# A recurrence with side work: fixed table of steps, half-precision history, and keys ahead of queries

## The diff under test

- The formulas give way to tables: PLAN names the step of each piece of each chunk, and VEC_GAP, VEC_REST, ACT_REST and PE_REST how many parts of the second half's chain an engine does in each step. The last part comes in step 85; the chain is cut into smaller parts on VectorE (one instruction a part, where it was two).
- The first FFN matmul reads the history of h in the two half-precision parts that the recurrence makes anyway, now kept for all steps (`h_off`, `h_low`), and w1 in two such parts (three products for one). The single-precision copy `hist`, one VectorE instruction a step, is gone. GpSimd splits w1 after ScalarE has scaled it.
- Ahead of the recurrence, keys are scaled, split and turned before queries; ScalarE copies the turned keys and VectorE the turned queries; the values `vaug` are made after the copies; a group's first scores wait for its own copies rather than for all.
- FFN pieces start at step 204 and spread over seven steps rather than six, with the gelu in two steps.

```diff
@@ placement
-        PAIR_EVERY = (7, 7, 7, 7, 5, 6, 6, 6)
-        CHUNK_FROM = {1: 0, 2: 18, 3: 40, 4: 72, 5: 94, 6: 119, 7: 144}
-        FFN_FROM = free_steps[CHUNK_FROM[7] + values_end(7)] + 3
-        FFN_EVERY = 6
+        PLAN = {
...
+            4: dict(co=87, ct=88, qk=(89, 90), qz=(91, 92), kt=92, vp=(96, 97), vb=(98, 99), sc=(98, 99, 100, 101, 103, 104, 107, 108),
...
+                    pv=(185, 186, 187, 192, 197, 198, 199, 200), nm=201, to=202, ot=203),
+        }
+        FFN_STEPS = [204, 209, 214, 224, 230, 236, 242, 248]
+        VEC_GAP = "00010011111110011110110111011000000000001111000000000000000011100000000001001110000100"
+        VEC_REST = "23232433031110211110020332333200000300003033000002020202000033100000232220003320232322"
+        ACT_REST = "00000000000000000001001000000000000010020000030030303030000000000000001200120001000000"
+        PE_REST = "00000000000000000000000000000000000000000000101212121200111200002223000000000000000000"
+        def go_on(chain, table, t):
+            for _ in range(int(table[t]) if t < len(table) else 0):
+                next(chain)
@@ GpSimd
+            nc.gpsimd.tensor_copy(w1_parts[:, 0], w1s[:]).then_inc(w1_ready, 1)
+            pool.wait_ge(w1_ready, 2)
+            nc.gpsimd.tensor_tensor(w1_parts[:, 1], w1s[:], w1_parts[:, 0], ALU.subtract).then_inc(w1_ready, 1)
@@ VectorE, before the scores
-            for a in (0, 1):
+            for a in (1, 0):
...
+            V.tensor_tensor(k_pair[:, :, 1:SLOTS:2, :], ...).then_inc(k_low, 1)
+            V.tensor_tensor(q_pair[:, :, 2:SLOTS, :], ...).then_inc(q_low, 1)
+            for g in range(NG):
+                vec.wait_ge(q_turned, g + 1)
+                V.tensor_copy(qS[:, g, :], bank[:, NG + g, :].bitcast(F16)).then_inc(qT_ready, 1)
             V.tensor_tensor(vaug[:]..., ALU.mult).then_inc(vaug_ready, 1)
...
-            for g in range(NG):
-                vec.wait_ge(k_turned, g + 1)
-                V.tensor_copy(kS[:, g, :], bank[:, g, :].bitcast(F16)).then_inc(kT_ready, 1)
@@ VectorE, a step
-                rest.go(t, 1)
+                go_on(second, VEC_GAP, t)
                 vec.wait_ge(th_act, t + 1)
-                V.tensor_tensor(h_off[:, k, :, 2], h_fac[:, k, :, 2], h_fac[:, k, :, 1], ALU.mult).then_inc(h_ready, 1)
+                V.tensor_tensor(h_off[:, t, :, 2], h_fac[:, k, :, 2], h_fac[:, k, :, 1], ALU.mult).then_inc(h_ready, 1)
...
-                V.tensor_tensor(hist[:, t, :], h_fac[:, k, :, 2], h_fac[:, k, :, 1], ALU.mult).then_inc(hist_ready, 1)
...
-                rest.go(t, 3 if jobs == 0 else 2)
+                go_on(second, VEC_REST, t)
@@ TensorE, scores
+                if k == 0 and bp == 0:
+                    pe.wait_ge(kT_ready, max(g + 1, 2 * min(w, 1) + 2))
+                    pe.wait_ge(qT_ready, g + 1)
...
-            pe.wait_ge(kT_ready, NG)
-            pe.wait_ge(qT_ready, NG)
-            pe.wait_ge(vaug_ready, 1)
@@ TensorE, first FFN matmul
-                    ins = T.matmul(bank[:, c % 2, f * P + a:f * P + z], w1s[:, f * P:(f + 1) * P],
-                                   hist[:, ...].rearrange("p t b -> p (t b)"), start=True, stop=True)
+                    for i, (w, h) in enumerate(((0, h_off), (1, h_off), (0, h_low))):
+                        ins = T.matmul(bank[:, c % 2, f * P + a:f * P + z], w1_parts[:, w, f * P:(f + 1) * P],
+                                       h[:, ...].rearrange("p t b -> p (t b)"), start=(i == 0), stop=(i == 2))
```

More of the change, by code:

```diff
@@ L316, in adaln_attention_lstm_ffn @@
         hb_ready = sem("hb_ready")
-        hist_ready = sem("hist_ready")
+        h_consts = sem("h_consts")
+        w1_ready = sem("w1_ready")
         gates_mm = sem("gates_mm")
@@ L381, in bank_free @@
             return m - 3 if c > 4 or u >= 4 else 0
-        PAIR_EVERY = (7, 7, 7, 7, 5, 6, 6, 6)
[L384 to L403, removed]
+        def values_of(c):
+            if c < 4:
+                return [(g, 0, c + 1) for g in range(NG)]
+            cut = (c + 2) // 2
+            return [(g, *part) for g in range(NG) for part in ((0, cut), (cut, c + 1))]
+        PLAN = {
+            0: dict(co=0, ct=1, qk=(2, 2), qz=(3, 4), kt=5, vp=(6, 7), vb=(8, 9), sc=(), mx=(), ex=(11, 12, 13, 14, 15, 16, 17, 18), tn=(), pv=(), nm=20, to=21, ot=22),
+            1: dict(co=0, ct=1, qk=(2, 3), qz=(4, 5), kt=5, vp=(6, 7), vb=(8, 8), sc=(8, 9, 13, 14), mx=(10, 11, 15, 16),
+                    ex=(11, 11, 12, 12, 16, 16, 17, 17), tn=(12, 12, 13, 13, 17, 17, 18, 18), pv=(15, 15, 18, 19), nm=20, to=21, ot=22),
+            2: dict(co=10, ct=13, qk=(16, 16), qz=(18, 19), kt=20, vp=(22, 23), vb=(30, 30), sc=(24, 25, 34, 35), mx=(31, 32, 36, 37),
+                    ex=(32, 32, 33, 33, 37, 37, 38, 38), tn=(33, 33, 34, 34, 38, 38, 39, 39), pv=(36, 37, 39, 40), nm=41, to=42, ot=43),
+            3: dict(co=32, ct=34, qk=(38, 38), qz=(40, 41), kt=41, vp=(43, 45), vb=(46, 46), sc=(54, 55, 68, 69), mx=(56, 57, 73, 74),
+                    ex=(57, 58, 59, 60, 76, 77, 78, 79), tn=(58, 59, 62, 63, 79, 85, 86, 87), pv=(70, 71, 86, 88), nm=89, to=90, ot=91),
+            4: dict(co=87, ct=88, qk=(89, 90), qz=(91, 92), kt=92, vp=(96, 97), vb=(98, 99), sc=(98, 99, 100, 101, 103, 104, 107, 108),
+                    mx=(100, 101, 104, 105, 108, 109, 110, 112),
+                    ex=(101, 101, 102, 102, 105, 105, 106, 106, 109, 109, 110, 110, 112, 112, 114, 114),
+                    tn=(102, 102, 103, 103, 106, 106, 107, 107, 111, 111, 113, 113, 114, 114, 115, 115),
+                    pv=(109, 110, 111, 112, 115, 116, 117, 118), nm=119, to=120, ot=121),
+            5: dict(co=100, ct=101, qk=(102, 103), qz=(104, 107), kt=107, vp=(113, 114), vb=(116, 117),
+                    sc=(112, 119, 120, 121, 123, 128, 129, 130), mx=(120, 121, 125, 126, 129, 130, 131, 132),
+                    ex=(121, 122, 122, 122, 126, 126, 127, 127, 130, 130, 131, 131, 134, 134, 136, 136),
+                    tn=(122, 123, 123, 124, 127, 127, 128, 128, 133, 133, 135, 135, 136, 136, 137, 137),
+                    pv=(131, 132, 133, 134, 137, 138, 139, 140), nm=141, to=142, ot=143),
+            6: dict(co=118, ct=119, qk=(122, 135), qz=(137, 138), kt=138, vp=(141, 143), vb=(144, 145),
+                    sc=(142, 144, 145, 146, 149, 150, 155, 160), mx=(146, 147, 152, 153, 158, 159, 161, 162),
+                    ex=(147, 147, 148, 148, 153, 153, 154, 154, 159, 159, 160, 160, 165, 165, 167, 167),
+                    tn=(148, 149, 150, 151, 154, 155, 156, 157, 163, 164, 165, 166, 167, 168, 169, 170),
+                    pv=(161, 162, 163, 164, 169, 170, 171, 172), nm=173, to=174, ot=175),
+            7: dict(co=147, ct=149, qk=(151, 152), qz=(155, 156), kt=156, vp=(165, 166), vb=(171, 172),
+                    sc=(167, 168, 173, 175, 178, 179, 183, 184), mx=(174, 175, 180, 181, 186, 187, 190, 191),
+                    ex=(175, 176, 176, 177, 181, 181, 182, 182, 187, 187, 188, 188, 191, 191, 195, 195),
+                    tn=(176, 177, 178, 179, 182, 183, 184, 185, 188, 189, 193, 194, 195, 196, 197, 198),
+                    pv=(185, 186, 187, 192, 197, 198, 199, 200), nm=201, to=202, ot=203),
+        }
@@ L406, in adaln_attention_lstm_ffn @@
         INPUTS_AT = {STEPS - 4: (0, 2), STEPS - 3: (2, 4), STEPS - 2: (4, 6), STEPS - 1: (6, 9)}
-        free_steps = [t for t in range(S) if t % STEPS not in INPUTS_AT]
-        free_of = {t: i for i, t in enumerate(free_steps)}
-        CHUNK_FROM = {1: 0, 2: 18, 3: 40, 4: 72, 5: 94, 6: 119, 7: 144}
         def attending(t):
[L412 to L416, removed]
@@ L419, in adaln_attention_lstm_ffn @@
[L419 to L422, removed]
-        FFN_FROM = free_steps[CHUNK_FROM[7] + values_end(7)] + 3
-        FFN_EVERY = 6
+            for c in range(1, CHUNKS):
+                if PLAN[c]["co"] <= t <= PLAN[c]["ot"]:
+                    yield c
@@ L426, in adaln_attention_lstm_ffn @@
         PIECES = [(c, 0, P) for c in range(CHUNKS - 1)] + [(CHUNKS - 1, 0, P - VP), (CHUNKS - 1, P - VP, P)]
         LAST = len(PIECES) - 1
-        FFN_STEPS = [FFN_FROM + FFN_EVERY * c for c in range(CHUNKS - 1)] + [S - VP // B]
         def feeding(t):
             for p, t0 in enumerate(FFN_STEPS):
-                if 0 <= t - t0 < 6:
+                if 0 <= t - t0 < 7:
                     yield p, t - t0
@@ L553, in _ @@
             nc.gpsimd.tensor_tensor(whb[:], wh[:], wha[:], ALU.subtract).then_inc(w_ready, 1)
+            pool.wait_ge(pv_mm, len(UNITS) // 2)
+            nc.gpsimd.memset(h_off[:, :, :, 0], -1.0).then_inc(h_consts, 1)
+            nc.gpsimd.memset(h_off[:, :, :, 1], 0.0).then_inc(h_consts, 1)
+            pool.wait_ge(w1_ready, 1)
+            nc.gpsimd.tensor_copy(w1_parts[:, 0], w1s[:]).then_inc(w1_ready, 1)
+            pool.wait_ge(w1_ready, 2)
+            nc.gpsimd.tensor_tensor(w1_parts[:, 1], w1s[:], w1_parts[:, 0], ALU.subtract).then_inc(w1_ready, 1)
         @block.scalar
@@ L617, in _ @@
```

(176 more changed lines are left out.)

53 lines of the change are left out of this document (20 added, 33 removed).

## The program it belongs to

```python
x = x + attn(cond(x, c))        # cond: hyperbolic attention block with FFN, 16 heads, adaLN
                                # attn: causal latent attention, 16 heads of 8
x = x + ffn(lstm(x, h0=c))      # lstm: 256 steps one after the other
# lstm step t:
a = x[:, t] @ Wx + b + h @ Wh   # i, f, o = sigmoid(...), g = tanh(...)
c = f * c + i * g
h = o * tanh(c)
# ffn
y = gelu(h_all @ w1 + b1) @ w2 + b2
```

## Where the time went without the edit

| what | before |
|---|---|
| median time | 602.72 us |
| profiled execution: its time, its span | 603.73 us, 601.6 us |
| busy: TensorE matmul, VectorE, ScalarE, GpSimd | 417.1, 380.2, 241.0, 20.5 us |
| first and last gate tanh (L799) | 156.4 us, 593.4 us |
| distance of gate tanhs late in the recurrence (590.18, 591.78, 593.38) | 1.60 us |
| granted TensorE clock, mean | 0.571 |

### Its profile

How to read it: one execution, slowest core, us unless ns; L and a number is a source line. 1 busy time by engine, 2 the same in 40 slices (tenths; PEclk the granted TensorE clock), 3 DMA queues, 4 the chain that set the end, 5 groups by cost and what they waited for, 6 DMA issues and landing times.

```text
span 601.6 us, 16120 instructions
## 1 busy us (share of the span) xinstructions
PE 417.1 (69%) x6237; PEld 320.7 (53%) x6237; DVE 380.2 (63%) x2221; ACT 241.0 (40%) x936; POOL 20.5 (3%) x31
## 2 busy tenths in 40 slices
PE   3353866678655986995457576767767684797996
PEld 2233644456544754874345454554555463676774
DVE  8889248367777656467755666667677766445442
ACT  1247866364334344234233343343343333333332
POOL 8021000000000000000000000000000000000000
PEclk9576886595555565555555555555555555556555
DMA  7400000000000000000000000000000000000000
GB/s 192 103 0 1 3 3 1 1 2 0 2 1 3 2 2 2 1 2 2 2 1 2 3 2 2 2 3 3 2 2 3 1 3 2 6 6 6 10 8 8
DMA packets 8968, 5.97 MB, mean 10 GB/s; under 512 B 2004, under 2 KB 8252, under 8 KB 8892
## 3 DMA queue, kind: packets, MB, share of 16 engines
q1 hardware_dynamic: 7708, 4.03, 2.7%
q10 hardware_dynamic: 1184, 0.92, 0.5%
HBM read 4.42 MB, written 0.52 MB: 8 GB/s over the span
## 4 chain that ended last, share of the span: by engine, by line
PE 39%; DVE 35%; ACT 19%; issue 6%; DMA 1%; ACTq 0%; DVEq 0%
PE bank L1727 15%; ACT h_fac L801 7%; DVE h_off L1356 6%; DVE pr L1349 5%; ACT gates L799 5%; PE bank L1554 5%; DVE gates L1352 4%; DVE h_fac L1350 3%; DVE mx L1289 2%; PE bank L1456 2%; PE bank L1627 2%; ACT ta L788 1%; PE bank L1623 1%; PE bank L1592 1%; PE bank L1529 1%
## 5 line engine op out<-in xcount | busy, mean ns | idle before, releaser
L1727 PE MATMUL bank<-h_off,wha 128*128 128x4 f16 x1020 | 69.0, 172 | 117.7 <-DVE h_off L1356 112.8
L1727 PEld LDWEIGHTS bank<-h_off,wha 128*128 128x128 f16 x1020 | 51.7, 109 | 172.6 <-DVE h_off L1356 168.9
L799 ACT ACTIVATE gates<-bank 128x16 f32<-128x16 f32 x256 | 47.2, 184 | 165.5 <-PE bank L1727 164.7
L801 ACT ACTIVATE h_fac<-gates 128x4 f32<-128x4 f32 x256 | 53.1, 207 | 113.4 <-DVE gates L1352 113.4
L1349 DVE SCALAR_TENSOR_TENSOR pr<-gates 128x8 f32<-128x8 f32 x256 | 42.4, 166 | 87.6 <-ACT gates L799 86.1
L1356 DVE TENSOR_TENSOR h_off<-h_fac 128x4 f16<-128x4 f32 x256 | 43.2, 169 | 63.8 <-ACT h_fac L801 63.4
L1727 PE MATMUL bank<-h_low,wha 128*128 128x4 f16 x1020 | 63.5, 167 | 0.0
L1727 PE MATMUL bank<-h_off,whb 128*128 128x4 f16 x1020 | 62.7, 166 | 0.0
L1358 DVE TENSOR_TENSOR_SCAN h_low<-h_fac,h_off 128x12 f16<-128x12 f32 x256 | 46.8, 183 | 8.7
L1554 PE MATMUL bank<-kT,qz 32*128 32x32 f32 (+7 forms) x256 | 51.1, 530 | 0.4 <-ACT kT L765 0.4
L1727 PEld LDWEIGHTS bank<-h_low,wha 128*128 128x128 f16 x1020 | 46.9, 104 | 0.0
(11 more groups left out here) (291 smaller groups left out, 729.1 us busy)
## 6 DMA issues: line engine op xcount, KB each, us to landing
x_tm<-in_x ACTq DMA_DIRECT2D x1, 512.0 KB, 5.3
x_tb<-in_x SPq DMA_DIRECT2D x4, 128.0 KB, 2.6
wf<-in_L_cond_w_f SPq DMA_DIRECT2D x2, 256.0 KB, 3.4
out_y<-tb SPq DMA_DIRECT2D x7, 64.0 KB, 2.8
ada_w<-in_L_cond_w_ada SPq DMA_DIRECT2D x1, 384.0 KB
ada_b<-in_L_cond_b_ada ACTq DMA_DIRECT2D x1, 384.0 KB, 5.8
w1s<-in_L_ffn_w SPq DMA_DIRECT2D x1, 256.0 KB
w2s<-in_L_ffn_w SPq DMA_DIRECT2D x1, 256.0 KB
```

The lines of the kernel that those rows point to most:

```text
L799: nc.scalar.activation(gates[:, k, 0:GW], src, ACT.Tanh, scale=1.0 / A_SCALE).then_inc(gates_act, 1)
L801: nc.scalar.activation(h_fac[:, k, :, 1], gates[:, 1 - k, 4 * B:5 * B], ACT.Tanh, scale=0.5).then_inc(th_act, 1)
L1727: ins = T.matmul(acc[:, g * B:(g + 1) * B], w[:, g, :], h, start=False, stop=True, skip_group_check=True)
```

## Timing with the edit

Faster: a run takes 3.3% less time than it did.

The changed kernel takes 582.39 us (median of 4 runs, 580.84 to 584.19), against 602.55 us before (4 runs). The ratio is 0.967, 95% interval 0.966 to 0.969. The prediction was 580 us, range 571 to 592.

The account below looks back on a forecast made before the run. The prediction took the recurrence to bound the kernel. From 602.7 us it took 5 for the start, 17 for delays in the recurrence and 0.5 for the end, giving 580 us, range 571 to 592.

Parts of the forecast that it names:

- The recurrence, predicted 17 us off: Recurrence steps: side work spread in smaller parts, plus VectorE room, takes away about 17 of 28 us of delays.
- the excess over undisturbed steps: Recurrence, first to last gate tanh: 437 us against about 409 for 255 undisturbed steps, some 28 us of delays.
- TensorE work longer than a gap: Recurrence steps: TensorE side work that is longer than a gap stays as delay; no separate size given.
- The history copy, predicted to give VectorE room: Each recurrence step: removing the copy gives VectorE 0.15 us more room but doesn't shorten the step's own chain.
- The start, predicted 5 us: Path to the first step: 1.6 us from values, about 1.9 from key copies, about 1.5 from turning; 5 us.
- 1.5 us off the turning of queries and keys: Ahead of the recurrence: first scores need one query group, saving about a quarter of the turning's second half.
- The end, predicted 0.5 us: Behind the last step: first FFN matmul (1.92 us) becomes three short half-precision products, about 0.5 us less.
- The strongest way to the other side: Recurrence steps: engines wait for each other, delays grow 28 to 40 us, about 609 us; slower overall given 0.04.
- The three terms: Whole kernel: start 5 us, recurrence 17 and end 0.5, taken off 602.7 to give 580 us.

## Review

### Why the prediction was right

**The main cause.** The 20 us come in the main (18.2 us in the profiled runs) from where side work, the attention, FFN and second-half pieces, is placed in the steps of the recurrence. With all of the placement put back and everything else new, the kernel took 601.0 us, against 602.6 to 603.5 before and 582.4 after. The steps' own chain was never the matter: undisturbed steps take 1.60 us in both kernels. Steps that side work delayed lost 28.2 us before and 10.0 after; with the old placement 28.8.

**The recurrence, predicted 17 us off, measured 18.2.** The forecast set the excess over undisturbed steps at 28 us, and the timeline gives 28.2 at 1.603 us for an undisturbed step. Its working has a slip: the 1.61 us a step that it read from a quiet stretch would make 411 us and an excess of 26; its 409 goes with the 1.60 us between late gate tanhs. That about 11 of the 28 would stay came from no row. It was a guess, and that 10.0 stayed is luck in the size. About half of the gain is the second half's chain: with only its old pacing and cuts put back the kernel took 591.2 us, 8.8 more than with all of the change. The other 9.8 us, up to the 601.0, are the steps of the chunks and the FFN. No run tells the chain's pacing from its finer cuts.

**How the placement works.** A side piece that isn't ready, or is longer than the gap, holds the step's instruction that stands behind it in its engine's program. In the kernel before, a VectorE square of the second half's chain waited for ScalarE in front of h_off, the half-precision part of h that the next step's matmuls need; h_off had its own input at 230.98 us and came at 232.45. The new table has such squares behind the step's last VectorE instruction and in halves, and the first 80 steps lose 0.4 us between gate tanh and h_off in place of 7.2. On TensorE eight matmuls of the chain (1.87 us) came on top of other pieces in one gap and held the step's own to 248.8 us; between the low part of h and the next gate tanh the first 80 steps lost 9.6 us before and lose 4.3. The Trainium skill says in "PSUM — Partial Sum Buffer", section "Engine vs sequencer instructions", that the queues of ScalarE, VectorE and GpSimd are strict FIFO. The trace agrees, with the 1.47 us that h_off stood behind the square.

**What stays.** The forecast said that TensorE work longer than a gap would stay, and it does. In steps 56 to 59 the changed kernel still does eight chain matmuls a step (1.85 us together), and each of these steps takes 2.03 us; steps 64 to 67 take 2.06 to 2.21 us.

**The history copy, predicted to give VectorE room.** The prediction counted 0.15 us of room a step among the reasons for the 17 us. That step failed: with the copy put back as one instruction a step, the kernel took 582.45 us, against 582.39 without it. It lies behind the scan that makes the low part of h, where VectorE idles 0.51 us in an undisturbed step even with it.

**The start, predicted 5 us, measured 1.25 in the profiled run.** Three other profiled runs with the same code ahead of the recurrence have 1.5 to 2.2. This term was mis-sized, for two reasons. First, the prediction took 1.5 us off the turning of queries and keys, since the first scores need one group of queries alone. TensorE has all 64 turnings in front of the scores in program order, and they took 5.5 us, no less than before; the values and the key copies did leave the path, and the scores came 3.2 us earlier, at 55.32 us. The lead over the kernel before was 4.3 us at 127 us (5.3 in two of the other runs), which is near the forecast. Second, the forecast left out what GpSimd had to do. Its fills of the new constants made a VectorE operation of four numbers a partition take 4.15 us, where it took 0.71 before, and the chain that ended last goes through it. With the fills moved to ScalarE that operation took 0.70 us and the kernel 580.02 us, 2.4 us less; 1.5 us of this show at the first gate tanh against the run nearest in its earlier times. The split of w1 on GpSimd, just ahead of the first step, stretched a second such operation from 0.15 to 1.12 us; that one was not moved and is read from the trace alone.

**GpSimd and VectorE.** In the trace, VectorE's small tensor_scalar (0.17 us in the same shape with GpSimd idle, 4.15 us here) ended with GpSimd's second fill, while a pair of reductions beside GpSimd's subtraction kept its usual 0.74 us. The Trainium skill has the rule in "SBUF — State Buffer", section "Who interferes with whom": the two share a port pair under an exclusive lock, a tensor_scalar can take it, a reduction never does, and the loser blocks fully. The trace agrees.

**The end, predicted 0.5 us, measured 1.5.** The first FFN matmul behind the last step fell from 1.92 to 0.50 us, 1.4 us: twelve half-precision matmuls replace eight at single precision, which took 0.24 us each although they had only 32 columns. The size of this term was wrong, its direction right.

**The strongest way to the other side did not come.** It was that parts of several engines would meet in one step and the delays grow to 40 us. They fell to 10.0.

**The sum.** The three terms were forecast at 22.5 us together and measured at 20.9 in the profiled runs. The start fell short by nearly 4 us, and the recurrence and the end made up about 2 of them; so the closeness of 580 to 582.4 us is in part luck.

### What to carry to other kernels

Where a recurrence sets the time, measure the undisturbed step, take the distance of every two steps, and sum the excess: that sum is what better placement can give, whatever the busy shares say. Split the excess at the point where one engine hands over to the next; it tells whose side work to move or cut. When a change adds work on an engine that seems idle, look at what its neighbours do at that moment: here a subtraction and two fills of 1.8 us on GpSimd stretched a VectorE operation of 0.17 us to 4.15.

### What the runs showed of the hardware

GpSimd's fill of 1,024 half-precision numbers a partition, every third place, took 1.80 and 1.86 us. ScalarE wrote the same pattern in 3.61 us for both, no faster. Eight single-precision matmuls with 128x128 weights take 1.85 us together with one column each and 1.92 us with 32 columns, both at a granted clock of 0.50, so the columns hardly count there.
